# Pairwise attention pooling on one core: the Gram matrices between chunks 1 and 2, one TensorE loop, the scaling of x on VectorE, y transposed and stored by one DMA

## The edit

- For every block but the first, the Gram matrices stand between chunks 1 and 2 of their block in place of ahead of chunk 6 (in the last block, of chunk 3), and use PSUM slot 2 in place of 0; the chunks' slots are dealt anew.
- From block 1 on, x is scaled by VectorE, directly behind the copy in `spread`; GpSimd keeps block 0 and the head columns.
- ScalarE copies the logits of an ended group after chunk 4 in place of after chunk 5.
- TensorE's loop runs over 63 blocks; only the last block stands outside.
- y is transposed by TensorE (`ident` grows to 128x128), copied by VectorE and stored by one DMA of 16 rows of 512 bytes, in place of 8 DMAs for the first 15 groups and 4 for the last.
- b_w and W_p have semaphores of their own.

```diff
-    CROSS_AT = CHUNKS // 2
-    LAST_CROSS_AT = 3
+    CROSS_AT, FIRST_CROSS_AT = 2, 6
...
@@ -79,17 +78,34 @@
...
-        return LAST_CROSS_AT if isinstance(v, int) and v == BLOCKS - 1 else CROSS_AT
...
-    SLOT = (1, 0, 2, 1, 0, 2, 1, 2, 0, 1, 0, 2)
-    EARLIER = (9, 10, 11, 0, 1, 2, 3, 5, "gram", 6, 8, 7)
-    GRAM_SLOT = 0
-    BEFORE_GRAM = 4
+        return FIRST_CROSS_AT if isinstance(v, int) and v == 0 else CROSS_AT
...
+    def place(item, v=1):
+
+        return cross_at(v) if item == "gram" else item + (item >= cross_at(v))
+
+    FIRST_SLOTS = (1, 0, 2, 1, 2, 0, 1, 2, 0, 1, 0, 2)
+    SLOTS = (1, 0, 1, 0, 2, 0, 1, 2, 0, 1, 0, 2)
+    GRAM_SLOT = 2
+    X_CHUNK = 2
...
+    def reads_before(item, v):
+
+        everything = (*range(CHUNKS), "gram")
+        slot, at = slot_of(item, v), place(item, v)
+        same = [place(other, v) for other in everything if slot_of(other, v) == slot and place(other, v) < at]
+        if same:
+            return ITEMS * v + max(same) + 1
+        if isinstance(v, int) and v == 0:
+            return None
+        return ITEMS * (v - 1) + max(place(other) for other in everything if slot_of(other) == slot) + 1
...
                                          ).then_inc(x_loaded, 16)
 
             def write_gram(v, slot):
-                sp.wait_ge(z_read, ITEMS * v + cross_at(v) + 1)
+                sp.wait_ge(z_read, ITEMS * v + place("gram", v) + 1)
                 for u in range(2):
                     for h in range(2):
                         at = (h ^ u) * D
...
@@ -248,13 +261,6 @@
                     v = GROUP_BLOCKS * g + m
                     if m == GROUP_BLOCKS - 1 and not (isinstance(g, int) and g < 2):
                         sp.wait_ge(pooled_ready, g - 1)
-                    if m == GROUP_BLOCKS - 1 and last:
-                        sp.wait_ge(y_ready, GROUPS - 1)
-                        for q in range(QUADS):
-                            for h in range(2):
-                                at = 32 * q + GROUP_STEPS * h
-                                sp.dma_start(y_dram[q, h, :, 0:GROUPS - 1], y_all[at:at + GROUP_STEPS, 0:GROUPS - 1],
-                                             allow_slow_non_contiguous=True).then_inc(early_y_stored, 16)
...
@@ -268,21 +274,16 @@
...
-            sp.wait_ge(y_ready, GROUPS)
-            for q in range(QUADS // 2):
-                store_last_y(sp, q)
-            sp.wait_ge(early_y_stored, 16 * 2 * QUADS)
-            sp.wait_ge(y_stored, 16 * QUADS)
+            sp.wait_ge(y_rows_ready, 1)
+            sp.dma_start(y_rows_dram, y_rows[:, :]).then_inc(y_stored, 16)
+            sp.wait_ge(y_stored, 16)
...
         @block.gpsimd
         def _(pool):
             nc.gpsimd.memset(ident[:, :], 0.0).then_inc(ident_ready, 1)
             pool.wait_ge(ident_ready, 1)
-            for j in range(2):
-                one = ident[j * D:j * D + FIELDS, :]
-                nc.gpsimd.affine_select(out=one, in_=one, compare_op=ALU.not_equal, fill=1.0, base=0,
-                                        pattern=[[-1, FIELDS]], channel_multiplier=1).then_inc(ident_ready, 1)
-                pool.wait_ge(ident_ready, j + 2)
+            nc.gpsimd.affine_select(out=ident[:, :], in_=ident[:, :], compare_op=ALU.not_equal, fill=1.0, base=0,
+                                    pattern=[[-1, P]], channel_multiplier=1).then_inc(ident_ready, 1)
...
@@ -291,25 +292,16 @@
                 nc.gpsimd.tensor_copy(head_w[:, step % BLOCK_STEPS, :, :],
                                       head_cols[:, :, at:at + TILE]).then_inc(head_w_ready, 1)
 
-            def scale_x(v):
...
-                pool.wait_ge(x_spread, v + 2)
-                if v == 0:
-                    pool.wait_ge(act_spread, 4)
-                    pool.wait_ge(cols_loaded, 16 * N_COLS)
-                else:
-                    pool.wait_ge(z_ready, ITEMS * (v - 1) + CROSS_AT + 1)
-                nc.gpsimd.tensor_scalar(x_scaled[:, :, :], x_wide[:, :, 0:FIELDS], wp_col[:, 0:1], None,
-                                        ALU.mult).then_inc(x_scaled_ready, 1)
...
-            scale_x(0)
+            pool.wait_ge(x_spread, 2)
+            pool.wait_ge(act_spread, 4)
+            pool.wait_ge(wp_col_loaded, 16 * 2)
+            nc.gpsimd.tensor_scalar(x_scaled[:, :, :], x_wide[:, :, 0:FIELDS], wp_col[:, 0:1], None,
+                                    ALU.mult).then_inc(x_scaled_ready, 1)
...
             for step in range(BLOCK_STEPS, STEPS):
-                if step % BLOCK_STEPS == 0:
-                    scale_x(step // BLOCK_STEPS)
                 place_heads(step)
...
@@ -323,11 +315,13 @@
 
                 dve.wait_ge(x_loaded, 16 * 4 * len(PIECES) * v)
                 dve.wait_ge(prod_ready, BLOCK_STEPS * v)
-                dve.wait_ge(z_ready, ITEMS * (v - 1) + CROSS_AT + 1)
+                dve.wait_ge(z_ready, ITEMS * (v - 1) + place("gram", v - 1) + 1)
                 nc.vector.transpose(x_wide[:, :, :].rearrange("p q f -> p (q f)"),
                                     x_rows[:, :, :, :].rearrange("p q j d -> p (q j d)")).then_inc(x_turned, 1)
                 dve.wait_ge(x_turned, v)
                 nc.vector.tensor_copy(x_wide[:, :, FIELDS:WIDE], x_wide[:, :, 0:OFFSETS]).then_inc(x_spread, 1)
+                nc.vector.tensor_scalar(x_scaled[:, :, :], x_wide[:, :, 0:FIELDS], wp_col[:, 0:1], None,
+                                        ALU.mult).then_inc(x_scaled_ready, 1)
...
@@ -400,6 +394,7 @@
             multiply(0, 0, slice(1, QUADS, 2))
             for i in range(1, BLOCK_STEPS):
                 multiply(0, i)
+            dve.wait_ge(wp_col_loaded, 16 * 2)
             spread(1)
...
@@ -411,6 +406,10 @@
             block_work(BLOCKS - 1, more=False)
             find_max(GROUPS - 1)
             pool_group(GROUPS - 1, 1, GROUPS // 2)
+            dve.wait_ge(y_turned, 1)
+            nc.vector.tensor_copy(y_rows[:, :].rearrange("g (t e) -> g t e", t=GROUP_STEPS),
+                                  z[0:GROUPS, 0, 0, 0:P].rearrange("g (e t) -> g t e", t=GROUP_STEPS)
+                                  ).then_inc(y_rows_ready, 1)
...
@@ -461,8 +460,8 @@
                     rectify(v, j)
                     if j == cross_at(v) - 1:
                         copy_gram(v, slot, writes)
-                        if ended is not None:
-                            copy_logits(ended)
+                    if j == 4 and ended is not None:
+                        copy_logits(ended)
...
@@ -483,9 +482,6 @@
                 v = BLOCKS - GROUP_BLOCKS + m
                 block_work(v, m % 2, v // 2, ended=GROUPS - 2 if m == 0 else None)
             exponentials(GROUPS - 1, logits[:, :, 0:HCOLS])
-            act.wait_ge(y_ready, GROUPS)
-            for q in range(QUADS // 2, QUADS):
-                store_last_y(act, q)
...
@@ -494,18 +490,11 @@
...
-            def gram_matrices(v, prod_of=None):
-
-                pe.wait_ge(x_scaled_ready, v + 1)
-                if prod_of is not None:
-                    pe.wait_ge(prod_ready, BLOCK_STEPS * v + prod_of + 1)
-                before = item(BEFORE_GRAM) if cross_at(v) > BEFORE_GRAM else EARLIER[BEFORE_GRAM]
-                pe.wait_ge(z_read, ITEMS * v + before + 1)
-                nc.tensor.sem_inc(z_claimed, 1)
+            def gram_matrices(v):
...
@@ -552,15 +522,29 @@
                     pe.wait_ge(first_prod_ready if k == 0 else prod_ready, 1)
                 elif k == 0:
                     pe.wait_ge(prod_ready, BLOCK_STEPS * v + i + 1)
-                claim_slot(v, j)
+                before = reads_before(j, v)
+                if before is not None:
+                    pe.wait_ge(z_read, before)
+                elif j == 1:
+                    pe.wait_ge(act_spread, 2)
+                elif j == X_CHUNK:
+                    pe.wait_ge(x_spread, 2)
+                    pe.wait_ge(act_spread, 4)
                 nc.tensor.sem_inc(z_claimed, 1)
                 chunk(v, j)
 
             def cross_work(v):
 
-                assert EARLIER[CROSS_AT] <= BEFORE_GRAM and CROSS_AT % THIRDS == 0
-                gram_matrices(v, prod_of=CROSS_AT // THIRDS)
-                chunk(v, CROSS_AT)
+
+                j = cross_at(v)
+                pe.wait_ge(x_scaled_ready, v + 1)
+                if j % THIRDS == 0:
+                    pe.wait_ge(prod_ready, BLOCK_STEPS * v + j // THIRDS + 1)
+                for item in ("gram", j):
+                    pe.wait_ge(z_read, reads_before(item, v))
+                nc.tensor.sem_inc(z_claimed, 1)
+                gram_matrices(v)
+                chunk(v, j)
 
             def open_logits():
 
...
@@ -616,39 +598,34 @@
                 first_half(v, 2)
                 chunks(1)
                 second_half(v, 2)
-                chunks(2, 3)
+                if following:
+                    cross_work(v + 1)
+                chunks(3)
                 first_half(v, 3)
-                chunks(4, 5)
+                chunks(4)
```

(89 more changed lines are left out.)

## What the kernel has to compute

```
row, col = np.triu_indices(F, k=1)                  # 741 pairs of the 39 fields
ip = x[:, row, :] * x[:, col, :]                    # B x 741 x 64
hidden = relu(einsum('bpd,da->bpa', ip, W_w) + b_w) # W_w is 64 x 64
logits = einsum('bpa,a->bp', hidden, W_h) + b_h[0]
a = softmax(logits, axis=1)[:, :, None]
pooled = sum(a * ip, axis=1)
y = pooled @ W_p + b_p                              # 2048 x 1
```

## The kernel as it stood

| | |
|---|---|
| time of the profiled execution; its span | 1061.95 us; 1060.2 us |
| TensorE matmuls, busy | 1034.4 us, 98% |
| VectorE, busy | 983.1 us, 93% |
| ScalarE, busy | 871.3 us, 82% |
| GpSimd, busy | 827.9 us, 78% |
| granted TensorE clock, mean | 0.996 |
| chain that ended last | TensorE 97%: chunks 61%, logits 31%, Gram matrices 5% |
| GpSimd's scaling of x, 128x624, x64 | 314.1 us, 4907 ns each |
| VectorE's copy in `spread`, 128x304, x63 | 20.2 us, 320 ns each |
| transpose on VectorE, waiting for the Gram matrices | 32.6 us, 39 times |
| weight load of the Gram matrices, idle before it | 40.6 us, 65 times |
| last y ready on VectorE | about 1051.3 us |

### Profiler output for the unedited kernel

One profiled execution on the slowest core, in us unless ns is written; L12 is line 12 of the kernel. 1 busy time (PEld: TensorE's weight loads), 2 busy tenths in 40 slices (PEclk: granted clock), 3 DMA queues, 4 the chain that ended last, 5 costly groups with the idle time before them and its releaser, 6 DMA issues.

```text
span 1060.2 us, 59040 instructions
## 1 busy us (share of the span) xinstructions
PE 1034.4 (98%) x24848; PEld 473.0 (45%) x24848; DVE 983.1 (93%) x485; ACT 871.3 (82%) x884; POOL 827.9 (78%) x327
## 2 busy tenths in 40 slices
PE   7999999999999999999999999999999999999995
PEld 3444455444444445444444454444444444544542
DVE  8899999999999999989999999999999999999990
ACT  5888888888888888888888888888888888888873
POOL 6897887858878688876879679786788868888790
PEclk9999999999999999999999999999999999999998
DMA  3134252432524324342342523325243243423422
GB/s 51 29 49 45 35 58 31 49 41 37 57 37 49 44 34 51 46 48 36 45 47 39 55 33 51 43 35 58 34 50 47 35 49 46 49 35 46 48 27 27
DMA packets 416138, 45.73 MB, mean 43 GB/s; under 512 B 416083, under 2 KB 416083, under 8 KB 416083
## 3 DMA queue, kind: packets, MB, share of 16 engines
q1 hardware_dynamic: 415695, 45.12, 34.8%
q10 hardware_dynamic: 388, 0.07, 0.0%
HBM read 26.59 MB, written 18.54 MB: 43 GB/s over the span
## 4 chain that ended last, share of the span: by engine, by line
PE 97%; issue 1%; ACT 1%; DMA 0%; DVE 0%; SPq 0%; DVEq 0%
PE z L543 61%; PE logits L579 31%; PE z L513 5%; ACT hidden L432 0%; DMA first_x_rows<-in_r_x_dram 0%; PE logits L569 0%; PE z L497 0%; ACT exps L455 0%; DVE neg_max L363 0%; DVE weighted L371 0%; SPq L228 0%; DVE exp_bias L365 0%; DVE y_all L377 0%; DVE inv_sum L374 0%; DVEq L376 0%
## 5 line engine op out<-in xcount | busy, mean ns | idle before, releaser
L432 ACT ACTIVATE hidden<-z,b_col 128x988 f32<-128x988 f32 x768 | 804.2, 1083 | 159.8 <-PE z L543 158.9
L354 DVE TENSOR_TENSOR prod<-x_wide 128x2964 f32<-128x2964 f32 (+1 forms) x257 | 848.0, 3349 | 8.3 <-PE z L543 1.7
L543 PE MATMUL z<-prod,w_tiles 64*32 64x494 f32 x12288 | 763.2, 576 | 0.0
L291 POOL COPY head_w<-head_cols 128x64 f32<-128x64 f32 x252 | 510.3, 2055 | 82.2 <-PE logits L579 80.2
L579 PE MATMUL logits<-hidden,head_w 64*32 64x371 f32 (+1 forms) x8192 | 444.0, 472 | 6.2 <-issue 4.9
L302 POOL TENSOR_SCALAR x_scaled<-x_wide,wp_col 128x624 f32<-128x624 f32 x64 | 314.1, 4907 | 125.9 <-DVE x_wide L330 120.0
L543 PEld LDWEIGHTS z<-prod,w_tiles 64*32 64x32 f32 x12288 | 251.0, 106 | 266.4 <-issue 223.6
L579 PEld LDWEIGHTS logits<-hidden,head_w 64*32 64x32 f32 x8192 | 173.7, 106 | 249.8 <-issue 242.6
L327 DVE STREAM_TRANSPOSE x_wide<-x_rows 128x1024 f32<-128x1024 f32 x63 | 78.5, 1246 | 36.0 <-PE z L513 32.6
L513 PEld LDWEIGHTS z<-x_wide,x_scaled 64*39 64x39 f32 x4096 | 45.3, 113 | 40.7 <-issue 40.6
L513 PE MATMUL z<-x_wide,x_scaled 64*39 64x39 f32 x4096 | 52.9, 204 | 1.5 <-ACT hidden L432 0.9
(11 more groups left out here) (23 smaller groups left out, 24.4 us busy)
## 6 DMA issues: line engine op xcount, KB each, us to landing
x_rows<-in_r_x_dram SPq DMA_DIRECT2D x252, 64.0 KB
gram<-gram_out SPq DMA_DIRECT2D x256, 47.5 KB
gram<-gram_out SPq DMA_DIRECT2D x256, 23.2 KB
values<-gram SPq DMA_DIRECT2D x128, 46.3 KB, 3.7
x_rows<-in_r_x_dram SPq DMA_DIRECT2D x252, 14.0 KB
first_x_rows<-in_r_x_dram SPq DMA_DIRECT2D x2, 78.0 KB
first_x_rows<-in_r_x_dram SPq DMA_DIRECT2D x1, 156.0 KB
out_dram<-y_all SPq DMA_DIRECT2D x8, 0.9 KB
```

The source lines that it names most:

```text
L291: nc.gpsimd.tensor_copy(head_w[:, step % BLOCK_STEPS, :, :], head_cols[:, :, at:at + TILE]).then_inc(head_w_ready, 1)
L354: nc.vector.tensor_tensor(out, one, other, ALU.mult).then_inc(ready, 1)
L432: nc.scalar.activation(hidden[:, i, :, CHUNK * k:CHUNK * (k + 1)], z[:, SLOT[j], :, 0:CHUNK], ACT.Relu, bias=b_col[:, 0:1]).then_inc(z_rea ...
L543: last = nc.tensor.matmul(z[col:col + TILE, SLOT[j], b, 0:CHUNK], w_tiles[row:row + D, col:col + TILE], prod[row:row + D, i, first:first + ...
```

## Timing with the edit

Faster: a run takes 1.0% less time than it did.

The kernel after took 1052.74 us, the median of four runs (1048.18 to 1055.07), beside 1065.04 us before (1061.03 to 1067.39). The ratio is 0.9898 with a 95% interval of 0.9864 to 0.9932: about 11 us faster (0.7% to 1.4%). The profiled execution has a span of 1048.9 us, 11.3 us less than before.

What follows compares the result with a forecast made beforehand. TensorE was taken to set the pace, VectorE just behind; after the change VectorE is level or the limit. From 64.14 to 62.9 us per group, times 16 about 20 us, plus perhaps 1 us at the end: 1046 us, range 1034 to 1063.

Steps and rivals of the forecast that it cites:

- the steady blocks: Repeated groups of four blocks: the later of TensorE and VectorE goes from 64.14 to 62.9 us per group, about 20 us overall.
- The single store of y ... saves perhaps 1 us of the end.: End of the kernel: one store of y, after a transpose and a copy, saves perhaps 1 us.
- In the new place the slot was read long before ..., so this wait goes.: Ahead of the Gram weight load: TensorE's PSUM slot wait goes, so TensorE alone needs about 62.5 us per group, from 64.14.
- So each block loses about 0.4 us on TensorE.: Gram weight load: 0.61 us of idle ahead of it, neighbours about 0.2, counted as about 0.4 us lost per block.
- VectorE's terms: VectorE per group: 62.7 us, plus 1.3 for scaling, minus 1.1 for multiplies freed of GpSimd's collision, gives 62.9.
- The loops: TensorE's loop form: claimed to give nothing.
- The forecast way to the other side: VectorE: scaling costs 0.66 us, multiplies get no shorter, 65.3 us per group, near 1083 us; slower by over 0.3%: chance 0.10.

## Afterwards

### Why the prediction was right in direction and range, and wrong in its reasons

The kernel got about 11 us faster, 1052.7 us where 1046 us was forecast with a range of 1034 to 1063 us. The main cause is the store of y. With the new store alone, in an otherwise unchanged kernel, the time fell by 0.77% (ratio 0.9923, interval 0.9894 to 0.9952), 8.2 us; with the old store put back into the changed kernel, nothing of the gain was left (ratio 1.0002, interval 0.9983 to 1.0021). So the forecast landed in its range by luck: it put about 20 us into the steady blocks and 1 us into the store. A group of four blocks, forecast to fall from 64.14 to 62.9 us, took 64.57 us before and 64.48 after, and the store gave the 8 us.

- "The single store of y ... saves perhaps 1 us of the end." This term was mis-sized: the end itself became 6.3 us shorter, and the time fell by 8.2 us. The last y was ready 8.9 us before the end of the span, and SyncE waited 6.9 us of this for the stores of single numbers to land; with rows of 512 bytes the whole way, transpose and copy included, is 2.6 us. I had the last y and the span in the table and did not ask what filled the 8.9 us between them. The chain of waits gave DMA 0%, because that chain ended with VectorE's last instruction; SyncE's own waits, which I did not read, held the number. Four DMAs from the same two queues as the old ones, but with rows of 512 bytes, ended as quickly (2.8 us), so neither the count of DMAs nor the second queue made the end long.
- The old store seems to have cost more than its end. Its early half, 8 DMAs of single numbers for the first 15 groups, went out while TensorE worked on the last group, and that group took 60.1 us; with the new store alone it took 57.8. Put back into the changed kernel, the old store lengthened the last group from 58.05 to 59.5 us, and one pair of chunks there took 3.12 us in place of 1.65. In both traces with the early stores, sets of weight loads a few microseconds behind them are broken up by 0.6 to 0.7 us where no semaphore stands; one trace without them has a single such break in its last group. What TensorE waited for is open. These are single traces, and the scatter between groups is of a similar size.
- "In the new place the slot was read long before ..., so this wait goes." This step, that the idle time ahead of the Gram weight load was a wait for a PSUM slot, failed, and with it the 1.6 us per group that TensorE was to save. The premise held: the slot was read 2.1 us ahead. But the 0.60 us of idle before the Gram weight load stayed, and a steady block stayed at 15.83 us. I had paired the idle time with ScalarE's read because that read ended 0.2 us before the load; both events fall there by chance. With the Gram matrices cut from 39 to 32 columns and all waits as they were, the idle time was gone and the kernel took 1038.0 us. The pause belongs to the change of the tile shape from 64x32 to 64x39 and goes wherever the Gram matrices go. The Trainium skill, in "TensorEngine Tiling (Array Packing)", section Key Properties, says that switching the tiling mode, not merely the tile, drains TensorE. The traces agree: 0.76 us from the first matmul of the logits to that of the Gram matrices with the change of shape, 0.63 us without.
- "So each block loses about 0.4 us on TensorE." This was mis-sized too. It took the idle time of the weight loads for a loss, while the matmuls ran on. With one tile shape throughout, a steady block fell from 15.83 to 15.63 us, and the span by 12.7 us over 64 blocks: 0.2 us per block.
- VectorE's terms were right in kind. The scaling took 0.54 us busy where 0.45 was estimated, and overlapped its neighbours on both sides. The four multiplies lost 0.5 us (13.31 to 12.80 us) where 0.37 was forecast, once GpSimd no longer scaled beside them. The unhindered block fell from 15.17 to 14.93 us. But I took 62.5 us per group for TensorE and so let VectorE set the new pace; with TensorE still at 4 x 15.83 = 63.3 us and the opening of the logits on top, a faster VectorE mostly waits: its transposes waited 19.1 us in all for the Gram matrices (32.6 before).
- How much the scaling on VectorE is worth is not settled. Given back to GpSimd, the changed kernel took 1056.6 us (ratio to before 0.9932, interval 0.9906 to 0.9959) beside 0.9898 for the whole change, but all parts other than the store together gave a ratio of 1.0002. In that kernel the Gram matrices also had to wait for GpSimd in some blocks, up to 0.85 us of idle time for 0.60, so its time is not VectorE's share alone. Something between nothing and half a per cent fits all runs.
- The loops were forecast to give nothing, and the changed kernel with its loop split again took 1050.8 us (ratio 0.9885), no slower than the whole change.
- The forecast way to the other side, VectorE as a slower limit at 65.3 us per group, did not come: the scaling was cheap and the multiplies did get shorter.

### What to carry to other kernels

Look at the last stretch, from the last result on an engine to the end of the span, as at a stage of its own, and read the DMA queue's own waits there; the chain of waits of the engines can leave it out. When idle time stands before a group of matmuls, check whether the tile shape changes at that point before pairing it with the nearest wait: a pause of that kind moves with the work, and a common shape took it away here. Price it from one group's first matmul to the next group's, not by the idle time of the weight loads, which matmuls can cover. Many numbers scattered one by one are better turned into rows by an idle engine first, even at the very end.

### What the runs showed of the hardware

- DMAs of single 4-byte numbers, 128 in four DMAs, kept the end waiting 6.9 to 7.3 us; four DMAs with four rows of 512 bytes each, and one DMA of 16 such rows, 1.0 to 1.1 us. The Trainium skill, in "DMA: Bandwidth & Descriptors", section Specifications, puts the smallest transfer for full rate at 512 bytes and says that below it the engine reads, modifies and writes; the order of the two waits agrees, though no run here tells that mechanism from another cost of small pieces.
- A change of tile shape on TensorE from 64x32 to 64x39 and back costs about 0.2 us per block (15.83 us with it, 15.63 without; 0.13 of this lies ahead of the Gram matrices), though the weight loads stand idle for 0.60 us. Without it, and with seven columns left out, the kernel took 1038.0 us, one run, beside a median of 1052.7 with it, and its span was 12.7 us shorter.
- A scaling of 128x624 numbers took 0.54 us on VectorE and, beside VectorE's multiplies, 4.9 us on average on GpSimd in the kernel before, and 6.3 with the scaling given back to GpSimd. On GpSimd it also slowed these: four took 13.26 us in a block with it and 12.80 without, and on the average of all blocks one took 3.31 and 3.25 us.
